# Clipped attention: weigh before score, reduce before clip, two tiles of P instead of three, eight query buffers instead of four

### What does this kernel compute?

```python
q = (query @ Wq + bq).reshape(B, Nq, H, D).transpose(0, 2, 1, 3)
k = (key_value @ Wk + bk).reshape(B, Nkv, H, D).transpose(0, 2, 1, 3)
v = (key_value @ Wv + bv).reshape(B, Nkv, H, D).transpose(0, 2, 1, 3)
attn = jnp.einsum('bhqd,bhkd->bhqk', q, k) * scale
attn = jnp.clip(attn, -CLAMP, CLAMP)
attn = jax.nn.softmax(attn, axis=-1)
attn = jnp.where(jnp.any(jnp.isnan(attn)), jnp.asarray(1.0 / Nkv, attn.dtype), attn)
x = jnp.einsum('bhqk,bhkd->bqhd', attn, v).reshape(B, Nq, Cq)
return x @ Wo + bo
```

### What does the change do?

Five things: P has two slots, so that a clip waits for the tile two before it instead of three; on TensorE the order in a step is `weigh`, `chunks`, `score`, `fifth_bank`; on VectorE `chunk_max` comes ahead of `clip_tile`; ScalarE empties the fifth bank one step sooner, with the turned maxima made one step later; and there are eight query buffers, filled four batches ahead.

```diff
-    QS = [sb(f"qs{s}", [128, HQ + 16], BF16) for s in range(4)]
+    QS = [sb(f"qs{s}", [128, HQ + 16], BF16) for s in range(8)]
...
-    P = sb("p", [128, 3, HQ])
+    P = sb("p", [128, 2, HQ])
...
-    MISC = {0: ("keys", 0), 1: ("keys", 1), 2: ("keys", 2), 3: ("pair", 0), 5: ("turn", 0),
+    MISC = {0: ("keys", 0), 1: ("keys", 1), 2: ("keys", 2), 3: ("pair", 0), 6: ("turn", 0),
             7: ("values", 0), 8: ("values", 1), 9: ("values", 2), 10: ("values", 3)}
...
             def place_queries(b):
-                if b.turn is not None or b.r >= 4:
-                    pool.wait_ge(S["scored"], b.lin(12, -36))
+                if b.turn is not None or b.r >= 8:
+                    pool.wait_ge(S["scored"], b.lin(12, -84))
...
             def body(b):
-                if (b + 3).there():
-                    place_queries(b + 3)
+                if (b + 4).there():
+                    place_queries(b + 4)
...
             def body(b):
                 for k in range(KT):
+                    weigh(b, k)
+                    of, c = chunk_of(b, k)
+                    if of.there():
+                        chunks(of, c)
                     if k + 2 < KT:
                         score(b, k + 2)
                     elif (b + 1).there():
                         score(b + 1, k + 2 - KT)
-                    weigh(b, k)
-                    of, c = chunk_of(b, k)
-                    if of.there():
-                        chunks(of, c)
                     fifth_bank(b, k)
...
-                    if n >= 3:
-                        empty(misc(b, n - 3))
+                    if n >= 2:
+                        empty(misc(b, n - 2))
                     elif (b - 1).there():
-                        empty(misc(b - 1, n + 9))
-                    for at, c in ((6, 0), (7, 1), (8, 2)):
+                        empty(misc(b - 1, n + 10))
+                    for at, c in ((5, 0), (7, 1), (8, 2)):
...
             def clip_tile(b, n):
...
-                if b.turn is not None or b.r or n >= 3:
-                    dve.wait_ge(S["weighed"], b.lin(12, n - 2))
+                if b.turn is not None or b.r or n >= 2:
+                    dve.wait_ge(S["weighed"], b.lin(12, n - 1))
...
             def body(b):
                 for k in range(KT):
+                    of, c = chunk_of(b, k)
+                    if of.there():
+                        chunk_max(of, c)
                     if k + 2 < KT:
                         clip_tile(b, k + 2)
                     elif (b + 1).there():
                         clip_tile(b + 1, k + 2 - KT)
-                    of, c = chunk_of(b, k)
-                    if of.there():
-                        chunk_max(of, c)
```

More of the change, by code:

```diff
@@ L1622, in queries @@
     def queries(b):
-        return QS[b.r % 4][:, 0:HQ].rearrange("p (m j q) -> p m j q", j=2, q=NQ)
+        return QS[b.r % 8][:, 0:HQ].rearrange("p (m j q) -> p m j q", j=2, q=NQ)
     def two(ap):
@@ L1713, in place_max @@
                 sp.dma_start(low[b.r % 2].rearrange("o (t n) -> (o t) n", t=8), LBT[:, :]).then_inc(S["lb_out"], 16)
-                sp.dma_start(QS[b.r % 4][96:99, 0:HQ].rearrange("r (m n) -> r m n", n=2 * NQ), MT[:, :]
+                sp.dma_start(QS[b.r % 8][96:99, 0:HQ].rearrange("r (m n) -> r m n", n=2 * NQ), MT[:, :]
                              ).then_inc(S[f"max_in{b.r % 2}"], 16)
@@ L1765, in place_queries @@
                                        qparts[part][64 * j:64 * j + 64, bass.ds(b.lin(NQ, 0), NQ)]
-                                       ).then_inc(S[f"q_in{b.r % 4}"], 16)
+                                       ).then_inc(S[f"q_in{b.r % 8}"], 16)
             def rest_of_keys(b, c):
@@ L1826, in _ @@
             split_keys(first)
-            pool.wait_ge(S["q_zeroed"], 4)
+            pool.wait_ge(S["q_zeroed"], 8)
             pool.wait_ge(S["q_split"], 1)
@@ L1834, in _ @@
             place_queries(first + 2)
+            place_queries(first + 3)
             batches(pool, body)
@@ L1901, in chunks @@
                     pe.wait_ge(S[f"keys_in{b.r % 4}"], uses(b, 4, 96))
-                    pe.wait_ge(S[f"q_in{b.r % 4}"], uses(b, 4, 192))
+                    pe.wait_ge(S[f"q_in{b.r % 8}"], uses(b, 8, 192))
                 if pair == 0 and (b.turn is not None or b.r >= 2 or (b.r, c) >= (1, 9)):
@@ L1909, in chunks @@
                     mm = nc.tensor.matmul(ps[:, CB[pair].start + a, 0:500],
-                                          QS[b.r % 4][0:96, m * 2 * NQ:m * 2 * NQ + 128],
+                                          QS[b.r % 8][0:96, m * 2 * NQ:m * 2 * NQ + 128],
                                           KS[b.r % 4][0:96, m * NK + p * 500:m * NK + (p + 1) * 500],
@@ L1941, in weigh @@
                     mm = nc.tensor.matmul(ps[32 * g:32 * g + VW, 4, c:c + 2 * NQ], VS[b.r % 2][:, j, m, :],
-                                          P[0:KP, j % 3, m * 2 * NQ:(m + 1) * 2 * NQ],
+                                          P[0:KP, j % 2, m * 2 * NQ:(m + 1) * 2 * NQ],
                                           start=(j == 0 and m < 4), stop=(j == KT - 1 and m >= 4))
@@ L1977, in _ @@
                 make_keys(first + 1, c)
-            pe.wait_ge(S["q_zeroed"], 4)
+            pe.wait_ge(S["q_zeroed"], 8)
             pe.wait_ge(S["keys_zeroed"], 4)
@@ L2073, in body @@
                     act.wait_ge(S["clipped"], b.lin(12, n + 1))
-                    nc.scalar.activation(two(P[0:KP, n % 3, :]), two(P[0:KP, n % 3, :]), ACT.Exp
+                    nc.scalar.activation(two(P[0:KP, n % 2, :]), two(P[0:KP, n % 2, :]), ACT.Exp
                                          ).then_inc(S["exped"], 1)
@@ L2099, in make_parts @@
                 dve.wait_ge(S["q_made"], 1)
-                qf, rest = (t[:, :, :].rearrange("p s n -> p (s n)") for t in (P[:, 0:2, :], LB))
+                qf, rest = (t[:, :, :].rearrange("p s n -> p (s n)") for t in (P, LB))
                 link(nc.vector.tensor_scalar(qf.rearrange("p (c n) -> p c n", c=NCH), ps[:, 0:NCH, 0:CH],
@@ L2122, in clip_tile @@
                 dve.wait_ge(S["scored"], b.lin(12, n + 1))
-                if b.turn is not None or b.r or n >= 3:
-                    dve.wait_ge(S["weighed"], b.lin(12, n - 2))
-                nc.vector.scalar_tensor_tensor(out=two(P[0:KP, n % 3, :]), in0=SB[n % 2][0:KP], scalar=0.0,
+                if b.turn is not None or b.r or n >= 2:
+                    dve.wait_ge(S["weighed"], b.lin(12, n - 1))
+                nc.vector.scalar_tensor_tensor(out=two(P[0:KP, n % 2, :]), in0=SB[n % 2][0:KP], scalar=0.0,
                                                in1=two(LB[0:KP, b.r % 2, :]), op0=ALU.min, op1=ALU.max
```

### Where does the old version spend its time?

How to read it: one execution, slowest core, us unless ns; L and a number is a source line. 1 busy time by engine, 2 the same in 40 slices (tenths; PEclk the granted TensorE clock), 3 DMA queues, 4 the chain that set the end, 5 groups by cost and what they waited for, 6 DMA issues and landing times. The chain is left out here.

```text
span 4612.7 us, 86562 instructions
## 1 busy us (share of the span) xinstructions
PE 3806.2 (83%) x32862; PEld 2499.7 (54%) x32862; DVE 2831.2 (61%) x3548; ACT 2038.4 (44%) x2875; POOL 1442.4 (31%) x1905
## 2 busy tenths in 40 slices
PE   7389889971838999997999997589676789888986
PEld 7156656640524666664666664267432455555663
DVE  8666556643425655544555553467545899989994
ACT  7166666640202333441344342166322566656653
POOL 0264444303042222312222320022103555545530
PEclk9689999985958999997999997899887899989997
DMA  6176666724522333312223320011002566656640
GB/s 169 38 150 149 136 134 145 153 48 160 205 46 68 84 84 86 89 54 64 79 81 84 87 74 23 25 52 42 1 17 62 133 142 144 143 117 141 141 108 15
DMA packets 197065, 434.62 MB, mean 94 GB/s; under 512 B 45707, under 2 KB 98877, under 8 KB 196588
## 3 DMA queue, kind: packets, MB, share of 16 engines
q1 hardware_dynamic: 122196, 338.87, 29.2%
q0 software_dynamic: 38912, 47.06, 4.8%
q10 hardware_dynamic: 35616, 43.97, 3.6%
HBM read 244.72 MB, written 32.67 MB: 60 GB/s over the span
## 5 line engine op out<-in xcount | busy, mean ns | idle before, releaser
L1446 DVE TENSOR_REDUCE L_mp<-ps 112x2 f32<-112x1000 f32 x384 | 458.1, 1198 | 512.0 <-PE ps L1268 508.5
L1305 PE MATMUL ps<-L_p,L_cn 125*97 125x448 f32 x1536 | 639.2, 538 | 0.0
L1429 ACT ACTIVATE L_p<-ps 125x896 f32<-125x896 f32 x384 | 352.2, 917 | 614.4 <-PE ps L1293 540.9
L2074 ACT ACTIVATE L_p<-L_p 125x896 f32<-125x896 f32 x384 | 364.9, 950 | 316.5 <-DVE L_p L2125 316.1
L2108 DVE TENSOR_REDUCE L_mp<-ps 112x2 f32<-112x1000 f32 x384 | 455.8, 1191 | 13.9 <-PE ps L1909 12.9
L911 ACT ACTIVATE L_p<-ps,rk 125x896 f32<-125x896 f32 x384 | 385.8, 1005 | 165.3 <-PE ps L789 146.2
L2125 DVE SCALAR_TENSOR_TENSOR L_p<-ps,xn 125x896 f32<-125x896 f32 x384 | 414.0, 1080 | 57.0 <-PE ps L1928 32.5
L1291 PE MATMUL ps<-L_qh,L_ch 97*125 97x448 f32 x768 | 386.2, 503 | 14.1 <-DMA L_qh<-L_mc 14.1
L1305 PEld LDWEIGHTS ps<-L_p,L_cn 125*97 125x97 f32 x1536 | 250.4, 163 | 205.8 <-issue 165.9
L1909 PE MATMUL ps<-L_ks,L_qs 96*128 96x500 bf16 x768 | 248.2, 410 | 91.0 <-DVE L_mp L2108 79.1
L1292 PE MATMUL ps<-L_ql,L_ch 96*125 96x448 f32 x768 | 284.5, 370 | 0.0
(11 more groups left out here) (518 smaller groups left out, 7266.9 us busy)
## 6 DMA issues: line engine op xcount, KB each, us to landing
L_ks<-L_k_part SPq DMA_DIRECT2D x288, 375.0 KB, 9.4
L_ks<-L_k_first SPq DMA_DIRECT2D x96, 375.0 KB, 7.1
moe_w<-in_L_w SPq DMA_DIRECT2D x64, 512.0 KB
L_cn<-in_ctxN SPq DMA_DIRECT2D x32, 568.4 KB
cs_ct<-in_ctxT SPq DMA_DIRECT2D x32, 562.5 KB, 4.3
L_raw<-in_ctxT SPq DMA_DIRECT2D x32, 562.5 KB
L_cr<-in_ctxT POOLq DMA_DIRECT2D x32, 562.5 KB, 4.9
L_ch<-in_ctxT POOLq DMA_DIRECT2D x32, 562.5 KB, 4.5
```

The lines of the kernel that those rows point to most:

```text
L1305: mm = nc.tensor.matmul(U[:, a, :], CN[s][:, j, :], P[:, n % 2, a * HALF:(a + 1) * HALF], start=(j == 0), stop=(j == KT - 1))
L1429: nc.scalar.activation(two(P[:, n % 2, :]), SB[n % 2], ACT.Exp).then_inc(S["exped"].sem, 1)
L1446: nc.vector.tensor_reduce(mp[:, 2 * k:2 * k + 2], ps[0:TT, bank:bank + 2, 0:500], AX.X, ALU.max).then_inc(S["chunk_maxed"].sem, 1)
L2074: nc.scalar.activation(two(P[0:KP, n % 3, :]), two(P[0:KP, n % 3, :]), ACT.Exp).then_inc(S["exped"], 1)
```

### How fast was the old version?

| what | value |
|---|---|
| time, median of 3 runs | 4588.75 us (4584.83 to 4614.27) |
| the profiled execution, its time and span | 4614.27 us, span 4612.7 us |
| whole span, busy | PE 83%, DVE 61%, ACT 44%, POOL 31% |
| clips (L2125), first and last start | 3602.6 to 4512.6 us, 384 of them |
| 4100 to 4300 us: DVE, PE, ACT, POOL busy of 200 us | 189.97, 178.57, 127.37, 109.98 |
| granted TensorE clock there | 0.95 of full speed |
| 3700 to 4500 us: GpSimd idle ahead of the queries' transfers (L1764) | 116.8 us |

### What was predicted before the run?

The prediction took VectorE to bound the stage, so that only its waits could be won. Loop 27 us plus copies 20 less waits won 30 made some 17 us slower: 4605 us, range 4560 to 4655.

### Faster or slower?

The edit cost 1.0% of the run time.

The changed kernel took 4645.25 us (median of 4 runs, 4640.62 to 4651.19), beside 4597.9 us for the kernel before in its runs (4584.83 to 4614.27). The ratio is 1.0104, 95% interval 1.0081 to 1.0128: some 47 us slower.

What follows compares the result with a forecast made beforehand.

Steps and rivals of the forecast that it cites:

- the step of 17 us: Whole stage: the forecast's net sum, 27 + 20 - 30, some 17 us slower than the kernel before.
- The likeliest class, within 1%: Whole kernel: time within 1% of before, given 66%; faster by over 1% had 7%, slower by over 1% had 27%.
- its three terms: Over the stage: 27 us lost to a new loop, 20 us to ScalarE's copies, 30 us won from VectorE's waits.
- The loop through the exponential: Clip to clip two steps on: 4.37 us against 4.22 by VectorE alone, 0.08 a step, 27 us over the stage.
- The handover estimated at 0.05 us: Inside the two-step loop: the estimated time for handing over to TensorE, part of the 4.37 us.
- the 2.19 that the loop gave: Per step from clip to clip: the forecast loop's length, stated as 4.37 us for two steps.
- VectorE's 2.11: Clip to clip on VectorE: clips and maxima without a gap take 2.11 us, taken to bound the stage.
- The 30 us won: Ahead of VectorE's clips: most waits for scores (28.7 us in 800) and low bounds (10.4) go, 30 us over the stage.
- ScalarE's copies a step sooner: In the three key steps: copies may delay the exponential by 0.2 us each, another 20 us.
- The query buffers: On GpSimd: the free query buffers only spare waits that nobody waits for.

### Why was the prediction right and where it was wrong?

The forecast was slightly slower, 4605 us in 4560 to 4655 us. The kernel took 4645.25 us against 4597.9, inside the range and on the forecast side, but the step of 17 us was 47 us. The likeliest class, within 1%, is not settled: the ratio was 1.0104, interval 1.0081 to 1.0128. That the time fell inside the range is in part luck: the sum lacked half of the main cause, and its three terms were each off, two of them too high and one too low, as told below.

**The main cause** is that the new orders tightened two chains at once, one through the keys' transfers, which the forecast did not have, and one through the exponential, which it had too large. With both eased (last key parts and maxima one step sooner, and half the exponential), the stage was 11.7 us longer than that of the kernel before with half the exponential, instead of 41.1; the two ratios, 1.0005 and 0.9963, are 0.42% apart instead of 1.04%.

**The keys.** The new orders bring each chunk forward against the clips by most of an instruction (the first chunk of a batch from 7.3 to 5.7 us behind the clip of step 0), while its keys still start from a step of ScalarE that is tied to the clips, and need 17.8 us of transfers. The chunk then started 0.1 us after the keys had landed, in the median, instead of 1.3 us. With the last key parts and the maxima made one step sooner, the stage fell from 951.1 to 932.4 us, and with half the exponential as well from 930.2 to 905.6 us: 18.7 and 24.6 us, of the 41.1 us by which the change had lengthened it. Some 6 us of that were waits for low bounds, which the kernel before had too, and with the keys sooner the clock was at its lower level for 102.3 us instead of 123.3, so that not all of it need be the keys. In 13 of the 32 batches, which ran at full clock in all of these kernels and took 26.73 us each before and 27.70 after, the keys sooner gave back 0.35 us alone and 0.57 with half the exponential.

**The loop through the exponential** (clip, exponential, weighing, chunk, maxima, and the clip two steps on; forecast at 27 us) is real but smaller. Halving the exponential (taking it of the first half of each row only) was worth 16.1 us of stage to the kernel before and 20.9 us to the changed one; with the keys sooner it was worth 26.8 us (932.4 to 905.6). So the change made the exponential dearer by 4.8 us, or by 10.7 us with the keys out of the way, each from single profiles; in those batches at full clock it was dearer by 0.25 and 0.47 us of some 27. The handover estimated at 0.05 us is what the trace has: an exponential ended at 4123.60 us and the weighing started at 4123.65. The step in value steps was 2.23 us, near the 2.19 that the loop gave, but there TensorE's own work took 2.23 us without a gap, and before the change already 2.17; the forecast set the loop against VectorE's 2.11 and had no term for TensorE. What the loop does is deny TensorE a lead: in the medians of the twelve steps, over the batches without the first two and the last two, weighing started 1.2 to 2.6 us behind the end of its exponential in the kernel before, and 0.05 to 0.45 us behind it in the changed one. TensorE used to weigh a tile whose exponential was long ready, so that a run of long steps could be absorbed. Median steps from clip to clip, over the batches, fit that: from clip 8 to 9, 9 to 10 and 10 to 11 they were 2.10, 2.11 and 2.10 us before, 2.26, 2.28 and 2.23 after, and 2.10, 2.10 and 2.15 in the changed kernel with half the exponential.

**The 30 us won** were counted and did not stay. The waits of the clips did fall as forecast, from 39.4 to 6.0 us in 800, but the idle time ahead of the maxima rose from 8.2 to 56.3 us. The forecast took the removed waits as time won. But a wait for TensorE, where TensorE is behind by its own work and its own waits, moves to the next instruction that needs it: here to the maxima, which wait for the chunk (35.2 us in 800). This step failed outright.

**ScalarE's copies a step sooner** were forecast to delay the exponential by 0.2 us in each of three key steps, 20 us in all. The trace shows less: the exponential started 0.03 to 0.05 us after the end of its clip in the median of these steps, and its mean delay in them was 0.12, 0.10 and 0.03 us, against 0.03 in each before (the same batches as above). That is 0.16 us a batch, some 5 us in the stage if all of it were passed on. And the sooner copies are what makes the orders bearable: with the new orders alone, on ScalarE's old schedule, the kernel took 4790.92 us, 1.0406 of before, with TensorE waiting for the fifth bank (44.3 us for the values alone in 800). How long the changed kernel would take without the copies' delay was not measured.

**The query buffers** were forecast to matter to nobody. With four buffers and three batches ahead put back in the changed kernel it took 4641.07 us, 1.0094 (1.0077 to 1.0111), no difference that can be told: right.

**What stays open.** With half the exponential and the keys sooner, the stage was still 11.7 us longer than that of the kernel before with half the exponential. In those two traces 5.2 us of it lie in the first two batches (58.5 against 53.3 us). TensorE's matmul records cover 801.3 us of the stage in the one and 790.3 in the other, so that the new order may cost TensorE itself some 11 us; no run separates that. In the changed kernel the last batch's clips, which have no chunks beside them, took 19.1 us against 14.5 before, alternately 1.4 and 1.9 us apart:

```profile
4516.38 1.09 DVE L2126 SCALAR_TENSOR_TENSOR L_p<-ps,xn 125x896 f32<-125x896 f32 x1 [0.76 <-PE ps L1929]
4517.78 1.09 DVE L2126 SCALAR_TENSOR_TENSOR L_p<-ps,xn 125x896 f32<-125x896 f32 x1 [0.30 <-PE ps L1929]
4519.63 1.09 DVE L2126 SCALAR_TENSOR_TENSOR L_p<-ps,xn 125x896 f32<-125x896 f32 x1 [0.76 <-PE ps L1929]
```

They wait for scores (L1929), which now stand behind the weighing, and that behind the exponential. A third slot of P would not help there: the score of a tile already stands behind the weighing that frees its slot. Behind the last clip the changed kernel took 106.6 us to its end against 100.1 before; why is open.

### What carries over to other kernels?

In a software pipeline, changing the order inside a step changes how many steps lie between a producer and its consumer. Write down for every chain that closes on itself (here clip to clip over two steps, fifth bank to fifth bank, and keys to chunk over a batch) its length and the steps it may take, and look at the transfers as well as at the engines: a chain with 1.3 us to spare in 30 shows no wait at all in the profile until something moves its deadline by 1.6 us.

A wait counts as won only if what it waited for comes sooner; otherwise it turns up at the next instruction. When an instruction on the suspected path is halved and the time moves little, look whether the other waits grew (the chunks' waits for keys went from 10.4 to 17.4 us) before the theory is dropped: here two limits stood side by side, and only easing both brought most of the loss back (to 1.0005; the kernel before with half the exponential was at 0.9963). The Trainium skill, "DMA: Bandwidth & Descriptors", section "Rules for kernel authors", advises to issue a DMA early, compute, and wait on its semaphore late; the trace agrees, in that the same transfers started a step sooner took the 10.4 us of waits away.

### What did the runs show of the hardware that was not expected?

The listed idle time hides part of a loss on VectorE. Summed over the records between the first and last clip, its instructions take 904.3 us before and 905.9 after. Before, neighbours overlap by 52.0 us in total and leave gaps of 58.7 us; after, they overlap by only 39.5 us and leave gaps of 85.8 us, of which 17.5 us are gaps of 0.16 us and less (3.7 us before). So of the 41 us only some 13 us are longer gaps; 12.5 us are overlap lost and 13.8 us gaps too short to be listed. The Trainium skill, "Perfetto Trace Analysis", section "Optimizing Scalar/DVE Operations", says that the write-acknowledgement half of an instruction's latency overlaps with the next instruction. This case's records agree that neighbours overlap: a clip of 1.08 us and a reduction of 1.19 us took 2.11 us from clip to clip in the kernel before (4165.08 to 4167.19 us), an overlap of 0.08 us at each of the two handovers, and 2.23 us in the changed kernel where the reduction had to wait for the chunk and started 0.03 us after the clip's end.

Executions differ in parts that are the same program. The feed-forward block ahead of this attention ended 20.9 us sooner in the profile of the changed kernel than in that of the kernel before (3472.2 against 3493.1 us for its last addition), with no change to it or to what comes ahead of it. The first clip started at 3602.6 and 3602.5 us in two of the eight profiles, whose mean granted clock was 0.892 and 0.893, and at 3579.3 to 3595.8 us in the six others, with 0.895 to 0.898. The four executions of the kernel before, one program, lie 29 us apart (4584.83 to 4614.27 us). Whether the clock is the whole reason is open. A difference of 41 us in a stage can so look like 25 us in the span.
